# A transformer block on eight cores: the residual summed in memory, value units by tile pairs, weight rounding in two steps

## The edit

1. The sum x + y1 is made in memory. `y1_hbm` is now `x2_hbm`; while the up projection runs, GpSimd's queue adds x to it in eight accumulating DMAs of 1 MB, one after every fourth up unit from unit 8 on. Behind `dn_rnd` it is read back with plain loads, all eight row blocks of column quarter 0 first, then quarter 1 and so on; quarter w > 0 waits until TensorE has done the first unit of quarter w - 1.
2. The first two value units of a group are multiplied for token tiles 0 and 1 (both units) and then for tiles 2 and 3.
3. The rounding of a weight unit on ScalarE is split: the scaling (`round_a`) stands at the end of a slot, the sign (`round_b`) in the next slot behind the exponentials and the probability copy; the units are taken one slot earlier.
4. The attention norm weight is loaded as one row of 8 KB and spread over the partitions by four TensorE multiplications; the rotation tables are loaded after the 48 weight units, and scaled after the mean and the first four units. The first context block is transposed in slot 95 through banks 7 and 6, and the partial maxima of the context (`part_max`) are taken in slots of their own.

```diff
@@ -169,10 +169,10 @@
-        return 82 + n - 44 if n >= 44 else 2 * n - 6
+        return 81 + n - 44 if n >= 44 else 2 * n - 7
     def or_slot(k):
-        return 19 + 4 * k
+        return 20 + 4 * k
...
@@ -187,9 +187,12 @@
         rnd_n["u", n] = n + 1
+    ra_n = {}
     for s in range(NQS):
-        if s in U_AT:
-            rnd_n["u", U_AT[s]] = len(rnd_n) + 1
+        if s - 1 in U_AT:
+            rnd_n["u", U_AT[s - 1]] = len(rnd_n) + 1
+        if s in U_AT and U_AT[s] not in U_V:
+            ra_n[U_AT[s]] = len(ra_n) + 1
         if s in OR_AT:
...
@@ -327,10 +330,10 @@
+        e.dma_start(out=anw_row, in_=anw_in).then_inc(S("anw_ld"), 16)
         for t in range(2):
             e.dma_start(out=x_s[t], in_=x_in[t * 128:(t + 1) * 128, :]).then_inc(S("x_ld%d" % t), 16)
-        for dst, src in ((identb, idb_in), (identf, idf_in), (quad, quad_in), (octm, oct_in), (maskb, mask_in),
-                         (anw_s, anw_in)):
+        for dst, src in ((identb, idb_in), (identf, idf_in), (quad, quad_in), (octm, oct_in), (maskb, mask_in)):
             e.dma_start(out=dst, in_=src).then_inc(S("const_ld"), 16)
...
@@ -340,9 +343,8 @@
             e.dma_start(out=mring[i % 8], in_=wqkv_u[unit_at(i)]).then_inc(S("mean_ld%d" % (i % 8)), 16)
-            if i == 20:
-                for dst, src in ((cosS, cos_in), (sinS, sin_in)):
-                    e.dma_start(out=dst, in_=src).then_inc(S("rope_ld"), 16)
+        for dst, src in ((cosS, cos_in), (sinS, sin_in)):
+            e.dma_start(out=dst, in_=src).then_inc(S("rope_ld"), 16)
         for j, (_, kind, i) in enumerate(seq):
...
@@ -391,16 +393,19 @@
             e.dma_start(out=upr[n % 4], in_=wup_u[n]).then_inc(S("up_ld%d" % (n % 4)), 16)
-        e.wait_ge(S("y1_st"), 16 * NTC)
-        for j in range(32):
-            tc, w = j // 4, j % 4
-            e.wait_ge(S("dn_rnd"), j + 1)
-            e.dma_start(out=x2_row(tc)[:, w, :], in_=x_in[tc * 128:(tc + 1) * 128, w * 512:(w + 1) * 512]).then_inc(
-                S("xp_ld%d" % (j % 4)), 16)
-            if j >= 2:
-                residual_add(e, j - 2)
-        residual_add(e, 30)
-        residual_add(e, 31)
+            if n >= 8 and n % 4 == 0 and n < 8 + 4 * NTC:
+                t = (n - 8) // 4
+                e.wait_ge(S("y1_st"), 16 * NTC)
+                e.dma_start(out=x2_hbm[t * 128:(t + 1) * 128, :], in_=x_in[t * 128:(t + 1) * 128, :],
+                            accum_op=ALU.add, max_dma_last_dim=8192).then_inc(S("x2_add"), 16)
+        e.wait_ge(S("x2_add"), 16 * NTC)
+        for w in range(4):
+            if w:
+                e.wait_ge(S("dn_t"), 64 * (w - 1) + 8)
+            for tc in range(NTC):
+                e.wait_ge(S("dn_rnd"), 4 * tc + w + 1)
+                e.dma_start(out=x2_row(tc)[:, w, :],
+                            in_=x2_hbm[tc * 128:(tc + 1) * 128, w * 512:(w + 1) * 512]).then_inc(S("x2r_ld%d" % w), 16)
         for tc in range(NTC):
...
@@ -419,12 +424,6 @@
-    def residual_add(e, j):
-        tc, w = j // 4, j % 4
-        e.wait_ge(S("xp_ld%d" % (j % 4)), 16 * (j // 4 + 1))
-        e.dma_start(out=x2_row(tc)[:, w, :], in_=y1_hbm[tc * 128:(tc + 1) * 128, w * 512:(w + 1) * 512],
-                    accum_op=ALU.add).then_inc(S("x2r_ld%d" % w), 16)
-
     def store_out(e, i):
...
@@ -439,8 +438,12 @@
-        e.wait_ge(S("const_ld"), 96)
         e.wait_ge(S("ones"), 6)
+        e.wait_ge(S("anw_ld"), 16)
+        for w in range(4):
+            e.matmul(pm[w][:], ones128[0:1, :], anw_row[:, w * 512:(w + 1) * 512], start=True, stop=True).then_inc(
+                S("anw_bc"), 1)
+        e.wait_ge(S("const_ld"), 80)
         for t in range(NTC):
...
@@ -534,12 +541,12 @@
         def at_middle(s):
+            if s == 95:
+                turn_cq(0, 1)
             if s - 1 in AT:
...
                 values(*AT[s - 2])
-            if s == 95:
-                turn_cq(0, 1)
             for t in range(1, NTC):
...
@@ -561,9 +568,15 @@
             at_start(s)
-            if kind == "v":
-                n = 12 * a + j
-                e.wait_ge(S("rnd"), rnd_n["u", n])
+            if kind == "v" and th == 0 and j < 2:
+                for kq in range(2):
+                    e.wait_ge(S("rnd"), rnd_n["u", 12 * a + kq])
+                    if kq:
+                        at_middle(s)
+                    for ti in (2 * j, 2 * j + 1):
+                        v_tile(s - j, a, th, kq, ti)
+            elif kind == "v":
+                e.wait_ge(S("rnd"), rnd_n["u", 12 * a + j])
                 for ti in range(4):
...
@@ -801,18 +814,25 @@
-        def round_w(kind, n, w):
+        def weight_of(kind, n):
             if kind == "u" and n < 8:
-                src = kept(n)
-            else:
-                src = fst[ST[kind, n] % 2]
+                return kept(n)
+            return fst[ST[kind, n] % 2]
+
+        def round_a(n):
+            if ("u", n) in p1_n:
+                return
+            src = weight_of("u", n)
+            if n >= 8:
+                e.wait_ge(S("fst_ld%d" % (ST["u", n] % 2)), 16 * (ST["u", n] // 2 + 1))
+            e.activation(out=src, in_=src, func=AF.Identity, scale=sw["qkv"], bias=cMAG).then_inc(S("rnd_a"), 1)
+
+        def round_b(kind, n):
+            src = weight_of(kind, n)
             if (kind, n) in p1_n:
...
             else:
-                if n >= 8:
-                    e.wait_ge(S("fst_ld%d" % (ST[kind, n] % 2)), 16 * (ST[kind, n] // 2 + 1))
-                A(e.activation(out=src, in_=src, func=AF.Identity, scale=sw[w], bias=cMAG))
-                A.wait()
+                e.wait_ge(S("rnd_a"), ra_n[n])
             if kind == "u" and n >= 8:
...
@@ -879,10 +899,12 @@
                     rms_of(t)
+            if s - 1 in U_AT:
+                round_b("u", U_AT[s - 1])
+            if s in OR_AT:
+                round_b("or", OR_AT[s])
             if s in U_AT:
-                round_w("u", U_AT[s], "qkv")
-            if s in OR_AT:
-                round_w("or", OR_AT[s], "o")
+                round_a(U_AT[s])
...
@@ -1011,17 +1033,18 @@
+        for w in range(4):
+            e.wait_ge(S("anw_bc"), w + 1)
+            C(e.tensor_copy(anw_s[:, w * 512:(w + 1) * 512], pm[w][:]))
+        e.wait_ge(S("const_ld"), 80)
         for t in range(NTC):
...
             e.wait_ge(S("x_ld%d" % (t % 2)), 16 * (t // 2 + 1))
-            if t >= 2:
-                C.wait()
+            C.wait()
             for w in range(4):
...
             e.bn_aggr(out=lnmv[t], in_=lnst[t % 2]).then_inc(S("ln_var"), 1)
-            if t == 0:
-                e.wait_ge(S("const_ld"), 96)
             if t >= 2:
...
@@ -1046,12 +1069,6 @@
         ln_copies(NTC - 1)
-        e.wait_ge(S("rope_ld"), 32)
-        for h in range(2):
-            e.wait_ge(S("sh_bc"), h + 1)
-            for tab in (cosS, sinS):
-                cs = slice(h * 512, (h + 1) * 512)
-                tt(tab[:, cs], tab[:, cs], pm[6 + h][:], ALU.mult).then_inc(S("rope_bc"), 1)
         e.wait_ge(S("mean_abs"), NQKV)
...
@@ -1078,6 +1095,12 @@
             first_pass("u", n, "qkv")
+        e.wait_ge(S("rope_ld"), 32)
+        for h in range(2):
+            e.wait_ge(S("sh_bc"), h + 1)
+            for tab in (cosS, sinS):
+                cs = slice(h * 512, (h + 1) * 512)
+                tt(tab[:, cs], tab[:, cs], pm[6 + h][:], ALU.mult).then_inc(S("rope_bc"), 1)
         C(ts(a_q, inv_sh, isw["qkv"]))
...
@@ -1191,14 +1214,15 @@
             for t in range(NTC):
-                if s == 82 + t:
+                if s == ((82, 83, 85, 87)[t] if t < 4 else qa_slot(t) - 6):
                     part_max(t)
...
                     ctx_bf16(t)
-                if t == 0 and s in (94, 95):
-                    ctx_copy(0, s - 94)
+                if t == 0 and s == 95:
+                    ctx_copy(0, 0)
+                    ctx_copy(0, 1)
                 if t and s == qa_slot(t) + 2:
```

More of the change, by code:

```diff
@@ L61, in build_program @@
     wpr_u = nc.dram_tensor("wpr_u", [NPR, 128, 2048], F32, kind="ExternalInput").ap()
-    anw_in = nc.dram_tensor("anw", [128, D], F32, kind="ExternalInput").ap()
+    anw_in = nc.dram_tensor("anw", [1, D], F32, kind="ExternalInput").ap()
     fnw_in = nc.dram_tensor("fnw", [128, D], F32, kind="ExternalInput").ap()
@@ L71, in build_program @@
     out_hbm = nc.dram_tensor("out", [T, D], F32, kind="ExternalOutput").ap()
-    y1_hbm = nc.dram_tensor("y1_hbm", [T, D], F32, kind="Internal").ap()
+    x2_hbm = nc.dram_tensor("x2_hbm", [T, D], F32, kind="Internal").ap()
     xo1_hbm = nc.dram_tensor("xo1_hbm", [T, D], F32, kind="Internal").ap()
@@ L126, in build_program @@
     x_s = [PV(32 + 8 * i, 128, D, F32) for i in range(2)]
-    anw_s = PV(48, 128, D, F32)
+    anw_s, anw_row = PV(48, 128, D, F32), PV(184, 1, D, F32)
     hraw = [PV(56, 128, D, F32), PV(72, 128, D, F32)]
@@ L361, in sync @@
                 e.wait_ge(S("o_ev"), 4 * t)
-                e.dma_start(out=y1_hbm[(t - 1) * 128:t * 128, :].rearrange("p (g c) -> p g c", g=8),
```

(24 more changed lines are left out.)

## The computation

```python
def attn(x, anw, fnw, qkv_w, o_w, up_w, down_w):      # bitlinear: activations rounded to 8 bits by row,
    h = rmsnorm(x, anw)                                # weights to -1, 0, 1 by the mean of abs(w)
    q, k, v = split(bitlinear(h, qkv_w))               # 16 heads of 128
    q, k = apply_rope(q, cos, sin), apply_rope(k, cos, sin)
    ctx = causal_softmax_attention(q, k, v)            # inside blocks of S // 8 = 256 tokens
    x1 = x + bitlinear(ctx, o_w)
    gate, val = split(rmsnorm(x1, fnw) @ up_w.T)       # 2 x 4096
    return x1 + bitlinear(silu(gate) * val, down_w)

def ffn(x, w_gate_up, w_proj):                         # ternary weights, one scale per group of 64
    gate, up = split(x @ ternary(w_gate_up).T)         # 2 x 8192
    return rms_norm(silu(gate) * up) @ ternary(w_proj).T

x = x + attn(_layernorm(x), ...)
x = x + ffn(_layernorm(x), ...)
```

## Where the time went without the edit

| quantity | before |
|---|---|
| median of 3 runs | 3090.91 us (3089.74 to 3324.5) |
| the profiled execution's own time | 3087.49 us |
| its span, slowest core | 3085.9 us (cores 3075.3 to 3085.9) |
| mean granted TensorE clock by core | 0.977 to 0.980 |
| TensorE busy | 2765.0 us (90%) |
| VectorE busy | 1700.3 us (55%) |
| ScalarE busy | 1554.9 us (50%) |
| chain that ended last, by engine | PE 77%, DMA 12%, ACT 4%, DVE 3%, issue 3% |

### Profiler output for the unedited kernel

How to read it: one execution, slowest core, us unless ns; L and a number is a source line. 1 busy time by engine, 2 the same in 40 slices (tenths; PEclk the granted TensorE clock), 3 DMA queues, 4 the chain that set the end, 5 groups by cost and what they waited for, 6 DMA issues and landing times.

```text
span 3085.9 us, 45794 instructions; the slowest of 8 cores (3075.3 to 3085.9 us)
## 1 busy us (share of the span) xinstructions
PE 2765.0 (90%) x17190; PEld 1557.2 (50%) x17190; DVE 1700.3 (55%) x2343; ACT 1554.9 (50%) x1447; POOL 134.8 (4%) x205
## 2 busy tenths in 40 slices
PE   0048999998999999739999999999999999999999
PEld 0023444444444444314445555555555557888888
DVE  3556565665422222622456666666666666565565
ACT  4773667743222221535446666666666665444443
POOL 0000000000000000140000000000000000010000
PEclk9989999999999999879999999999999999999999
DMA  9976445415477766694433333333333334455552
GB/s 309 340 247 223 151 152 196 158 51 155 111 173 170 175 157 137 170 267 141 164 137 137 137 133 132 134 136 137 137 137 137 136 134 150 156 183 172 164 164 97
DMA packets 97129, 501.23 MB, mean 162 GB/s; under 512 B 10256, under 2 KB 26768, under 8 KB 47504
## 3 DMA queue, kind: packets, MB, share of 16 engines
q1 hardware_dynamic: 69632, 396.58, 37.3%
q0 software_dynamic: 23824, 76.56, 11.5%
q10 hardware_dynamic: 3456, 25.17, 2.4%
HBM read 506.66 MB, written 25.17 MB: 172 GB/s over the span
## 4 chain that ended last, share of the span: by engine, by line
PE 77%; DMA 12%; ACT 4%; DVE 3%; issue 3%; POOL 0%; SPq 0%; ACTq 0%; DVEq 0%; POOLq 0%
PE pall L711 29%; PE pall L622 14%; PE pall L748 14%; DMA arena<-wqkv_u 6%; PE pall L676 6%; PE pall L659 4%; DMA arena<-x 3%; PE pall L598 3%; PE pall L557 2%; DMA arena<-wo_u 2%; PE pall L687 1%; PE pall L581 1%; DVE arena L994 1%; ACT arena L823 1%; ACT arena L814 1%
## 5 line engine op out<-in xcount | busy, mean ns | idle before, releaser
L711 PE MATMUL pall<-arena 128*128 128x512 bf16 x4096 | 907.2, 380 | 0.2 <-issue 0.2
L988 DVE TENSOR_TENSOR arena<-arena 128x2048 bf16<-128x2048 bf16 (+3 forms) x736 | 828.4, 1133 | 77.8 <-DVE arena L988 33.5
L923 ACT ACTIVATE arena<-arena 128x2048 bf16<-128x2048 f32 x192 | 366.7, 1910 | 568.3 <-DVE arena L988 566.6
L711 PEld LDWEIGHTS pall<-arena 128*128 128x128 bf16 x4096 | 395.9, 98 | 454.8 <-issue 3.1
L748 PE MATMUL pall<-arena 128*128 128x256 bf16 x4096 | 459.1, 273 | 0.0
L622 PE MATMUL pall<-arena 128*128 128x512 bf16 x2048 | 444.4, 380 | 0.7 <-DVE arena L1061 0.7
L748 PEld LDWEIGHTS pall<-arena 128*128 128x128 bf16 x4096 | 401.6, 98 | 47.2
L928 ACT ACTIVATE arena<-arena 128x2048 bf16<-128x2048 f32 x192 | 366.5, 1909 | 48.5 <-PE pall L711 39.1
L988 DVE TENSOR_TENSOR arena<-arena,pall 128x512 f32<-128x512 f32 (+1 forms) x322 | 203.9, 682 | 323.3 <-PE pall L622 320.5
L622 PEld LDWEIGHTS pall<-arena 128*128 128x128 bf16 x2048 | 200.7, 98 | 242.9 <-issue 3.1
L985 DVE TENSOR_SCALAR arena<-pall 128x128 bf16<-128x128 f32 (+2 forms) x195 | 64.9, 333 | 419.5 <-PE pall L676 417.3
(11 more groups left out here) (107 smaller groups left out, 2014.5 us busy)
## 6 DMA issues: line engine op xcount, KB each, us to landing
arena<-wgu_u SPq DMA_DIRECT2D x128, 1024.0 KB, 4.9
arena<-wqkv_u SPq DMA_DIRECT2D x64, 1024.0 KB, 5.9
arena<-wdn_u SPq DMA_DIRECT2D x64, 1024.0 KB, 6.7
arena<-wpr_u SPq DMA_DIRECT2D x64, 1024.0 KB, 5.0
arena<-wo_u SPq DMA_DIRECT2D x32, 1024.0 KB, 5.7
arena<-wup_u POOLq DMA_DIRECT2D x64, 512.0 KB, 6.9
arena<-wqkv_u ACTq DMA_DIRECT2D x24, 1024.0 KB, 11.9
arena<-x SPq DMA_DIRECT2D x16, 1024.0 KB, 8.8
```

The source lines that it names most:

```text
L711: mm = e.matmul(pm[o % 5][:], kc(wqg[u % 3])[:, k, :], svq_t(k)[:, th * 512:(th + 1) * 512], start=k == 0, stop=k == KD - 1)
L923: e.activation(out=wab[u % 2], in_=stg[n % 2], func=AF.Abs).then_inc(S("tw_abs"), 1)
L988: return e.tensor_tensor(out=out, in0=a, in1=b, op=op)
```

## Timing with the edit

Run time went up by 1.1%.

The changed kernel takes 3123.61 us (median), the kernel before 3091.32 us in the same comparison. The ratio of the undisturbed runs is 1.0107, with a 95% interval of 1.0087 to 1.0127: slower by 1.1%. The profiled execution took 3121.24 us and its slowest core has a span of 3119.7 us, 33.8 us more than before (3085.9).

What follows compares the result with a forecast made beforehand. The prediction aimed at TensorE's 46.4 us wait between up and down projection, and at DMA engines full in the first 180 us. Gains of 45 + 6 + 2 + 3 = 56 us gave 3035 us, range 3020 to 3056 us.

Steps and rivals of the forecast that it cites:

- the two-step rounding: Value, query and key slots: addresses 8.0 us that transposes wait behind the exponentials; 2 us counted as gain.
- The residual, down projection: Between up and down projection: TensorE's 46.4 us wait for the first quarter's eviction goes; 45 us off.
- the strongest way to a slower kernel: Up projection: sums holding GpSimd's queue 35 us each stall it about 15 us eight times; about 3155 us.
- the value tile pairs: Value units: VectorE's four evictions cost TensorE 10.9 us; tile pairs should win about 6 us.
- the start: First 180 us: less norm-weight loading and later rotation tables save 6 us, 3 lost to earlier table scaling; 3 net.

Runs made afterwards that it cites:

- the residual alone: The kernel before with only the residual changed (sums in memory during the up projection, reload by column quarters): 3062.95 and 3064.27 us, ratio 0.9905.

## Review

### Why the prediction was wrong

**The main cause of the measured outcome.** The kernel got slower because of the rounding in two steps with the slots that came with it. The value, query and key slots went from 421.2 to 485.3 us. With the rounding and its slots alone put back, the changed kernel took 3050.34 us instead of 3123.61, 1.5% less than the kernel before; with them alone added to the kernel before, the kernel took 2.2% more. The mechanism is a loop. Two staging buffers hold the loaded weight units, and a buffer is free again when ScalarE has taken the sign of its unit. ScalarE now does so one slot after the scaling, behind the exponentials of the next attention block, so the next load starts late for the slot that wants it. VectorE, which works through its program in order, waits for that load (10.32 us in one case, 13.20 in the next) ahead of the evictions of value products, whose banks TensorE needs, and ahead of the next row maxima, which the next exponentials need; and behind these comes the next sign. TensorE's waits for the value evictions grew from 13.7 to 45.8 us and are the largest part of its lost time. Leaving the delayed sign but putting VectorE's scaling behind the evictions and the row maxima gave back 50 us (3073.28 us) and brought those waits to 13.1 us; leaving the new slots but putting the sign back behind the scaling gave back 73 us (3050.92 us). How much of it goes through the evictions and how much through the row maxima no run separates, but where only row maxima stand behind the loads, from the second to the sixth attention block of a group, the changed kernel takes 46.0 us and the kernel before 45.6. The Trainium skill, in "PSUM — Partial Sum Buffer", section "Engine vs sequencer instructions", says that the queues of ScalarE, VectorE and GpSimd are strictly first in, first out; VectorE's timeline, with the evictions and row maxima right behind the 10.32 us wait, agrees.

**The step that failed.** The prediction took the two-step rounding for a gain of 2 us, read from the 8.0 us that transposes waited behind the exponentials. It looked at the wait that the edit addresses and not at what the split holds on to: it never asked when the staging buffer comes free, though the profile before already had VectorE waiting 31.0 us for output weights and 33.2 us for the others in that stretch. Those waits said that the loads had no slack to give. In the kernel before they were mostly hidden, since TensorE was busy 391.43 of 421 us. What the runs showed in place of the 2 us gain is a loss: the slots are 66.9 us longer when the two-step rounding alone is added to the kernel before, and 76.7 us longer (485.3 against 408.6) when it is added to all the other parts. The transposes' own wait did not fall either; it went from 8.0 to 15.9 us.

**The residual, down projection: right, a little small.** The prediction took 45 us off for plain reloads by column quarter, made while VectorE still rounds. The stretch from the last up matmul to the last down matmul lost 48.2 us (304.7 to 256.5), and TensorE's wait of 46.4 us is gone.

**The residual, up projection: left out of the sum.** The prediction named the eight sums of 1 MB, on the queue of the up weights, as the strongest way to a slower kernel, 15 us each if a sum held the queue for 35 us. In its own sum they stand at nothing, though no row gave their length. They cost 18 us: with the sums left out the kernel took 3105.83 us instead of 3123.61, and the up projection 448.8 us instead of 467.4. In the changed kernel a sum landed 25.1 us after its issue, but only 7.6 to 11.2 us after the weight load ahead of it, so the 35 us were too long and nothing was too short. Four weight loads and one sum take the queue about 31.3 us (an estimate from the median distances of their landings, 5.5 and 9.3 us), and TensorE takes four units in 27.6 us; the lead of the four buffers is used up, and TensorE waits up to 4.3 us at a time. The waits add up to 11.9 us, and the slower clock (0.98 instead of 1.00) makes TensorE busy 452.31 instead of 445.37 us for the rest. The core's DMA engines are at 0.99 of their time while the sums run and were at 0.73 before. The Trainium skill, in "DMA: Bandwidth & Descriptors", section "Two DMAs through the same engine are not ordered", says that within one queue of one DMA engine descriptors start in order; the weight loads and sums, which land in the order of their issue, agree.

**The small terms.** For the value tile pairs 6 us were forecast: the wait that they aim at fell from 10.9 to 3.5 us in the changed kernel. For the start 3 us were forecast: the first value matmul came at 197.9 instead of 200.1 us, but over the kernels of this study it lies between 197.9 and 201.4 us with that part and between 200.1 and 203.9 us without, so the size is near the scatter. No run separates the two; all parts but rounding and residual together are the difference between the residual alone (3063 us, ratio 0.9905) and the changed kernel with the rounding put back (3050.34 us, ratio 0.9846), measured on two chips: 13 us by the times and 18 by the ratios, whose intervals leave about 11 us either way, against the 9 us forecast.

Put together, the forecast of -56 us was -45 - 6 - 2 - 3, and what came was -48.2 for the gap, +18.4 for the sums, +64.1 in the slots with every part's share in them, and -0.5 for the rest: +33.8 us. The rounding had the wrong sign, and the sums' cost was left out.

### What to carry to other kernels

Before a step that releases a buffer is moved later in an engine's program, find who loads into that buffer, who waits for the load, and what stands behind that wait in the waiter's own program; where that leads back to the moved step, the loop's length is the new pace. A wait for a load belongs behind the work that other engines are waiting for, not ahead of it. And when work is moved to an idle stretch on a queue that something else needs on time, add up all that the queue has to land while the consumer works through its buffers, and look at how full the DMA engines already are there. Here the sums all ran in the first half of the up projection, with the DMA engines at 0.99 of their time, and the second half had them at 0.63; spreading the eight sums over both halves would be the first thing to try, which was not tried.

### What the runs showed of the hardware

An accumulating DMA of 1 MB from memory to memory landed 25.1 us after its issue (25.6 and 26.2 us with the residual alone and with the rounding put back), with weight loads of the same queue in flight ahead of it; it followed the load ahead by 7.6 to 11.2 us. The time from issue to landing is thus mostly the queue's, and taken for the transfer's own it misleads by more than half. A plain store of 1 MB from the same kernel's on-chip memory landed in 5.3 us. And a stretch that waits often costs twice: the same 2135 matmuls took 391.43 us at a granted clock of 0.97 and 406.64 us at 0.91, so about a quarter of the 64 us lost in the slots was slower work and not waiting.
